# Two graph layers on one core: the sums of the second gathered group move one quad later in two of the three layers

**Profile.** The page is one execution under the profiler, slowest core; times in us unless marked ns, Lnnn a source line. Parts: engine busy times, 40 slices in busy tenths (PEclk is TensorE's granted clock), DMA queues, the critical chain, the costliest instruction groups (busy, mean ns, idle before and its releaser), DMA issues. The chain is left out here.

```text
span 7368.2 us, 131677 instructions
## 1 busy us (share of the span) xinstructions
PE 5535.3 (75%) x46539; PEld 5008.5 (68%) x46540; DVE 4115.6 (56%) x8551; ACT 2985.8 (41%) x5016; POOL 4409.2 (60%) x4309
## 2 busy tenths in 40 slices
PE   2556555556656889898798989787888888878886
PEld 1555555555555888888688888676777777767773
DVE  5555555555554666666666666614444444444444
ACT  2444444444444877777777777600000000000000
POOL 3777777777773444444244444227777777777740
PEclk8777777777777999999899999856777777777765
DMA  7555555565553544444344444213333333333221
GB/s 171 201 200 191 205 205 204 208 209 193 200 193 115 193 157 172 160 169 157 124 172 159 170 166 163 86 49 80 79 82 83 79 78 79 82 81 81 78 50 35
DMA packets 579329, 1023.64 MB, mean 139 GB/s; under 512 B 205428, under 2 KB 402546, under 8 KB 565830
## 3 DMA queue, kind: packets, MB, share of 16 engines
q1 hardware_dynamic: 415250, 722.87, 28.5%
q0 software_dynamic: 137216, 285.72, 13.5%
q10 hardware_dynamic: 26676, 12.92, 0.6%
HBM read 806.56 MB, written 214.59 MB: 139 GB/s over the span
## 5 line engine op out<-in xcount | busy, mean ns | idle before, releaser
L741 POOL DMA_INDIRECT work<-table,idx x1584 | 1533.8, 968 | 1432.5 <-DVE idx L862 840.3
L1519 POOL DMA_INDIRECT work<-table,idx x1616 | 1679.5, 1039 | 758.1 <-issue 513.8
L1063 PE MATMUL wps<-work 128*128 128x136 f32 x10404 | 1685.9, 310 | 146.0 <-ACT work L933 142.0
L830 DVE TENSOR_TENSOR work<-nps,ring 128x544 f32<-128x544 f32 (+1 forms) x1326 | 943.9, 712 | 1414.0 <-PE wps L1063 1372.5
L1063 PEld LDWEIGHTS wps<-work 128*128 128x128 f32 x10404 | 1461.2, 210 | 194.1 <-ACT work L933 190.9
L731 POOL DMA_INDIRECT slots_d<-xden x1088 | 1178.1, 1083 | 364.2 <-issue 315.8
L933 ACT ACTIVATE work<-work 128x512 f32<-128x512 f32 (+1 forms) x1326 | 813.6, 614 | 1055.2 <-DVE work L834 1042.0
L1052 PE MATMUL nps<-zall,work 128*128 128x128 bf16 (+1 forms) x15606 | 1186.7, 230 | 35.6 <-ACT work L942 3.3
L1052 PEld LDWEIGHTS nps<-zall,work 128*128 128x128 bf16 x15606 | 1027.8, 104 | 128.6 <-ACT work L942 89.6
L942 ACT ACTIVATE work<-work,onec 128x512 bf16<-128x512 bf16 (+1 forms) x1326 | 946.5, 714 | 43.2
L834 DVE TENSOR_TENSOR work<-nps,ring 128x512 f32<-128x512 f32 (+1 forms) x1326 | 898.9, 678 | 102.6 <-PE nps L1052 98.4
(11 more groups left out here) (263 smaller groups left out, 5203.7 us busy)
## 6 DMA issues: line engine op xcount, KB each, us to landing
ring<-slots_d SPq DMA_DIRECT2D x102, 3315.0 KB, 11.0
work<-in_edge_attr SPq DMA_DIRECT2D x195, 512.0 KB
xden<-in_edge_attr SPq DMA_DIRECT2D x136, 512.0 KB, 4.9
slots_d<-xden SPq DMA_DIRECT2D x68, 994.5 KB
work<-in_edge_attr SPq DMA_DIRECT2D x201, 256.0 KB
work<-table,idx POOLq DMA_INDIRECT x3200
slots_d<-xden SPq DMA_DIRECT2D x68, 663.0 KB
slots_d<-xden POOLq DMA_INDIRECT x1088
```

What stands on the lines that cost most here:

```text
L741: nc.gpsimd.indirect_dma_start(gx[:, s, j * D:(j + 1) * D], None, table, bass.IndirectOffsetOnAxis(ap=idx[:, s, j:j + 1], axis=0),).then_i ...
L830: nc.vector.tensor_tensor(edst[:, i, 0:n, :], iotap.unsqueeze(1).to_broadcast([P, n, SW]), slotted[:, par, q * QT:q * QT + n, D:D + 1].to_ ...
L1063: last = nc.tensor.matmul(wps[par][:, 0:SW], emsg[:, i, t * D:(t + 1) * D], edst[:, i, t, :], start=(q == 0 and t == 0), stop=(q == QUADS ...
L1519: nc.gpsimd.indirect_dma_start(gx[:, s, j * DH:(j + 1) * DH], None, table2, bass.IndirectOffsetOnAxis(ap=idx[:, s, j:j + 1], axis=0)).then ...
```

**Starting point.**

| What | Value |
|---|---|
| Median of three runs | 7374.66 us |
| Profiled execution, its own time | 7369.91 us |
| Its span in the profile | 7368.2 us |
| TensorE matmul busy | 5535.3 us (75%) |
| VectorE busy | 4115.6 us (56%) |
| ScalarE busy | 2985.8 us (41%) |
| GpSimd busy | 4409.2 us (60%) |
| TensorE busy, 3600 to 4200 us | 541.92 of 600 us, granted clock 0.97 |
| ScalarE busy, 3600 to 4200 us | 473.82 of 600 us |
| VectorE busy, 3600 to 4200 us | 402.06 of 600 us |

**Computes.**

```python
x = x + L0_gnn_ref(relu(layernorm(x)), (src, dst), edge_attr_128, ...)
# L0_gnn_ref:
for i in range(3):
    msg = relu(x[src] + edge_attr)
    aggr = segment_sum(msg, dst, num_segments=6250)
    h = x + aggr
    h = relu(bn(h @ W1[i] + b1[i]))
    h = bn(h @ W2[i] + b2[i])
    if i != 2: h = relu(h)
    x = h
x = x + L1_gnn_ref(relu(layernorm(x)), edge_attr_64, src, dst, ...)   # attention layer
```

**Change tried.** In layers l = 1 and 2 TensorE does `window(m - 1, 1)` at the end of its quad 11 and not 10, and VectorE does `add_window(m - 1, 1)` at the end of quad 12 and not 11. The first layer keeps both. The quads are counted from 0. Nothing is computed otherwise.

```diff
@@ VectorE, iteration @@
                             if q == 9:
                                 add_window(m - 1, 0)
-                            if q == 11:
+                            if q == (11 if l == 0 else 12):
                                 add_window(m - 1, 1)
@@ TensorE, iteration @@
                             if not begin and q == 8:
                                 window(m - 1, 0)
-                            if not begin and q == 10:
+                            if not begin and q == (10 if l == 0 else 11):
                                 window(m - 1, 1)
```

**Forecast.** The prediction took TensorE to bound layers 1 and 2; 66 windows times 1.87 us is 123 us, less a few us for waits that reappear, so 118 us less and 7257 us, with a range of 7238 to 7297.

**After the run.** The changed kernel takes 7179.41 us, the median of four runs (7165.25 to 7183.32). The kernel before took 7374.53 us in the four runs that stand beside it (7365.16 to 7378.26).

A forecast was written before the change was run, and what follows sets the result against it.

The forecast's parts named there:

- That TensorE bounds the two layers, and that the wait at the window is its largest: Layers 1 and 2: TensorE busy 541.92 of 600 us; its wait for the second group's ReLU 110.1 us in 59 recorded waits.
- That the window put behind the next quad's sums, gather and spread would find its ReLU ready: TensorE, quad 11: sums and gather occupy it until about 3025.1, spread follows; the ReLU ends at 3024.76.
- That the wait would not come back on another engine: ScalarE, message ReLU of quad 11: with the gather 1.9 us earlier, its idle 3.01 us shrinks and ScalarE keeps up.
- That the later addition on VectorE would not wait: VectorE: the addition goes behind quad 12, whose gather comes after the window anyway, so no wait.
- The sum, 66 times 1.87 us, 123 less a few: Layers 1 and 2, 33 windows each: 123 us saved, less a few us for supergroups where part of the wait reappears.
- The size of the term that the sum had, 118 us: TensorE's wait at the second group's window in layers 1 and 2: removing it was to save 118 us.
- The strongest way to the other side: Wait returns at next select or message ReLU; VectorE's addition delays next first quad, 30 us in all: 7404 us; slower 0.03.

**Why the prediction was right about the wait and wrong about the sum.**

The main cause of the 195 us: in layers 1 and 2 TensorE, which bounds them, waited about 1.87 us in each of 66 supergroups for a ReLU that ScalarE took too late, and behind 46 of these waits its clock fell to 1.2 GHz for a short time. With the change the wait shrank to about 0.15 us and the falls ended. With the wait filled by 28 useless matmuls, so that the window came no earlier and only the clock was kept up, the kernel took 7287.34 us where the kernel before took 7379.6. With the window alone moved, so that most of the wait went as well, it took 7174.16, and the changed kernel 7179.41. The first step is 92 us and the second 113 us, or 108 to the changed kernel.

- **That TensorE bounds the two layers, and that the wait at the window is its largest: right.** The recorded wait of 110.1 us in 59 times for the ReLU disappeared from the list, and a supergroup became shorter.
- **That the window put behind the next quad's sums, gather and spread would find its ReLU ready: nearly.** The window now starts 0.24 us after the ReLU's end, as it did before the change when it waited, and 0.21 us after the last spread matmul began. With the ReLU taken one quad earlier that last distance is 0.06 us. So about 0.15 us a time is still lost, 10 us in 66.
- **That the wait would not come back on another engine: right.** ScalarE's idle 3.01 us ahead of the next message ReLU closed up without delaying TensorE, whose other waits stayed as they were (31.1 us before, 34.2 after, in the same 850 us and over more supergroups).
- **That the later addition on VectorE would not wait: right, but the move was not needed.** With the addition left at its old quad VectorE waited 108.5 us for the window, and the time was 7174.16 us. In the traces the two layers are then 10.7 us shorter than in the changed kernel, so the later addition costs a little; the times are too close to show it.
- **The sum, 66 times 1.87 us, 123 less a few: this step failed.** It took TensorE's clock as the same before and after and so put what the clock gives back at nothing, though the granted clock of 0.97 stood in the table before. That 0.97 is a mean of full speed and of short stretches at half, 46 in the two layers behind the 66 waits: behind such a wait the sums took 1.87 us and not 1.15, the gather 1.49 and not 0.83, and the supergroup about 33.6 us and not 32.0. The missing term can be read from the two layers' length in the traces, from the first to the last addition of a supergroup: 2273.3 us before, 2186.9 with the wait filled, 2084.5 with the change. So the clock brought 86.4 us and the shorter wait 102.4, together 188.8. By the clock records the 46 stretches are 157 us at half speed, so about 78 us lost, and by supergroups it is 46 times about 1.65 us, 76.
- **The size of the term that the sum had, 118 us: a little too large.** The change brought 102.4 us of it. With the ReLU one quad earlier and the window and its addition in their old places the two layers take 2062.9 us, 124.0 less than with the wait filled: that is all of 66 times 1.87 us, 123. The change falls 21.6 us short of it, by the wait of 0.15 us that is left and by the later addition.
- **The strongest way to the other side, all of the wait returning: did not happen.** No new wait of that size took its place on TensorE. Of the delay that went with it, 30 us by VectorE's later addition, the traces show 10.7.

What ties the clock to this wait and not to the layer's load in general is that filling it was enough. The shorter waits for the message ReLUs of other quads, up to 0.8 us each, stayed with the wait filled, and none of the 46 falls to half clock was left. How many matmuls of the filling were needed was not tried.

The Trainium skill tells of such a case in "TensorE: Matmul & The Clock Gate", section "HAM oscillation — how this bites in real kernels": there a wait for data in every tile let TensorE's clock fall, and each next tile started at half clock. The trace agrees in kind: here half clock followed 46 of 66 waits of about 1.87 us. The waits of which the Trainium skill tells there are longer, about 3 to 5 us, and the fall comes behind every one. The same page of the Trainium skill, in Part 1, has two states, 1.2 and 2.4 GHz. The trace agrees: its clock records in the two layers hold only half and full speed, and two stretches of 7 us that were both fully busy got 63 and 80 matmuls done.

**What to carry to other kernels.**

A wait on TensorE can cost more than its length: before summing waits, look whether the same matmuls take longer behind them, and whether a granted clock of 0.97 is one level or a mean of two. Where an engine that runs its list in order waits for a late producer, either the consumer can move back or the producer forward; here taking the ReLU one quad earlier, in ScalarE's idle time (7163.85 us), did as much as moving the matmuls (7174.16 us), and it left no wait where the moved matmuls left 0.15 us. Whether a wait has gone or only shrunk shows in the distance from the producer's end to the consumer's start: 0.23 us before and 0.24 after, against 1.61 where nothing waited. If the wait can't be removed, matmuls that fill it can still be worth their place: 28 of them took the time from 7379.6 to 7287.34 us.

**What the runs showed of the hardware.**

A wait of about 1.87 us in a supergroup of 32 us was followed by a fall to half clock in most cases but not in all: 46 falls for 66 waits, with waits of 1.86 and 1.87 us on both sides. The length of the wait alone does not say whether the clock falls, and what decides it stays open. With 28 matmuls in the wait (1.73 us) there was no fall. Behind a wait that was followed by one, eight records of sums went from 1.15 to 1.87 us and twelve of gather from 0.83 to 1.49, and a supergroup became about 1.65 us longer.
